# Graph attention kernel: layer-norm statistics moved from VectorE's bn_stats and bn_aggr to an accumulated sum and a ScalarE pass of squares

### Which function is being tuned?

```python
mask = rel_edges == 0
for k in range(L):                       # L = 2
    q = jnp.einsum('bnd,fd->bnf', x, Wq[k]) + bq[k]
    kk = jnp.einsum('bnd,fd->bnf', x, Wk[k]) + bk[k]
    scores = jnp.einsum('bof,bif->boi', q, kk) / SCALE
    scores = jnp.where(mask, -10000000000.0, scores)
    attn = jax.nn.softmax(scores, axis=2)
    attn = jnp.where(mask, 0.0, attn)
    ctx = jnp.einsum('boi,bid->bod', attn, x)
    ctx = jnp.einsum('bnd,ed->bne', ctx, Wc[k])
    x = layer_norm(x + ctx, ln_g[k], ln_b[k])
```

### What was edited?

VectorE's pass that makes y also accumulates its row sum. ScalarE turns the sum into the negated mean, and then squares y plus that negated mean with the row sum accumulated; both stand in its program after the Exp of the step and before the projections' copies, with a wait on a semaphore of its own between the two. `bn_stats` and `bn_aggr` are gone. GpSimd makes variance plus epsilon from the summed squares in one `tensor_scalar`, and adds the negated mean where it subtracted the mean; the last two tiles' pass on VectorE does the same.

```diff
@@ -146,8 +146,10 @@
         has_edge = sb("has_edge", [P, RING])
         weight = sb("weight", [P, RING])
         y = sb("y", [P, RING, D])
-        stats = sb("stats", [P, RING, 6])
-        moments = sb("moments", [P, RING, 2])
+        y_sum = sb("y_sum", [P, RING])
+        minus_mean = sb("minus_mean", [P, RING])
+        squares = sb("squares", [P, D])
+        spread_sum = sb("spread_sum", [P, RING])
         var_eps = sb("var_eps", [P, 1])
         rstd = sb("rstd", [P, 1])
         last_var_eps = sb("last_var_eps", [P, 2])
@@ -192,7 +194,7 @@
         inverted = sem("inverted")
         weighted = sem("weighted")
         y_made = sem("y_made")
-        stats_made = sem("stats_made")
+        mean_made = sem("mean_made")
         moments_made = sem("moments_made")
         norm_step = sem("norm_step")
         last_var_made = sem("last_var_made")
@@ -419,13 +421,13 @@
 
                 done = p * (STEPS * 5) + 5 * u
                 pool.wait_ge(moments_made, p * STEPS + (u + 1))
-                nc.gpsimd.tensor_tensor(var_eps[:, :], moments[:, r, 1:2], eps[:, :],
-                                        ALU.add).then_inc(norm_step, 1)
+                nc.gpsimd.tensor_scalar(var_eps[:, :], spread_sum[:, r:r + 1], 1.0 / D, EPS,
+                                        ALU.mult, ALU.add).then_inc(norm_step, 1)
                 pool.wait_ge(norm_step, done + 1)
                 nc.gpsimd.tensor_tensor(rstd[:, :], var_eps[:, :], minus_half[:, :],
                                         ALU.pow).then_inc(norm_step, 1)
-                nc.gpsimd.tensor_tensor(centred[:, :], y[:, r, :], moments[:, r, 0:1].to_broadcast([P, D]),
-                                        ALU.subtract).then_inc(norm_step, 1)
+                nc.gpsimd.tensor_tensor(centred[:, :], y[:, r, :], minus_mean[:, r:r + 1].to_broadcast([P, D]),
+                                        ALU.add).then_inc(norm_step, 1)
                 pool.wait_ge(norm_step, done + 3)
                 nc.gpsimd.tensor_tensor(normed[:, :], centred[:, :], rstd[:, :].to_broadcast([P, D]),
                                         ALU.mult).then_inc(norm_step, 1)
@@ -445,8 +447,9 @@
             for i in range(2):
                 u = STEPS - 2 + i
                 pool.wait_ge(moments_made, (PAIRS - 1) * STEPS + u + 1)
-                nc.gpsimd.tensor_tensor(last_var_eps[:, i:i + 1], moments[:, u % RING, 1:2], eps[:, :],
-                                        ALU.add).then_inc(last_var_made, 1)
+                r = u % RING
+                nc.gpsimd.tensor_scalar(last_var_eps[:, i:i + 1], spread_sum[:, r:r + 1], 1.0 / D, EPS,
+                                        ALU.mult, ALU.add).then_inc(last_var_made, 1)
                 pool.wait_ge(last_var_made, i + 1)
                 nc.gpsimd.tensor_tensor(last_rstd[:, i:i + 1], last_var_eps[:, i:i + 1], minus_half[:, :],
                                         ALU.pow).then_inc(last_rstd_made, 1)
@@ -485,6 +488,16 @@
                     nc.scalar.activation(probs_ps[:, :], masked_scores[:, :], ACT.Exp,
                                          bias=neg_max[:, r:r + 1], scale=-1.0,
                                          accum_out=row_sum[:, r:r + 1]).then_inc(probs_made, 1)
+                u = g - LAG - 1
+                if exists(p, last, u):
+
+                    r = u % RING
+                    act.wait_ge(y_made, p * STEPS + (u + 1))
+                    nc.scalar.activation(minus_mean[:, r:r + 1], y_sum[:, r:r + 1], ACT.Identity,
+                                         scale=-1.0 / D).then_inc(mean_made, 1)
+                    act.wait_ge(mean_made, p * STEPS + (u + 1))
+                    nc.scalar.activation(squares[:, :], y[:, r, :], ACT.Square, bias=minus_mean[:, r:r + 1],
+                                         accum_out=spread_sum[:, r:r + 1]).then_inc(moments_made, 1)
                 projections(p, groups_of(last, g))
                 if exists(p, last, g):
 
@@ -623,26 +636,18 @@
                     nc.vector.scalar_tensor_tensor(out=y[:, r, :], in0=ctx_ps[u % 2][:, 0:D],
                                                    scalar=weight[:, r:r + 1],
                                                    in1=nodes[node_set(p, u // TILES)][:, u % TILES, :],
-                                                   op0=ALU.mult, op1=ALU.add).then_inc(y_made, 1)
+                                                   op0=ALU.mult, op1=ALU.add,
+                                                   accum_out=y_sum[:, r:r + 1]).then_inc(y_made, 1)
                 if exists(p, last, v):
 
                     r = v % RING
                     dve.wait_ge(inverted, 2 * (p * STEPS + v) + 2)
                     nc.vector.tensor_tensor(weight[:, r:r + 1], inverse[:, r:r + 1], has_edge[:, r:r + 1],
                                             ALU.mult).then_inc(weighted, 1)
-                if exists(p, last, u):
-                    r = u % RING
-                    dve.wait_ge(y_made, p * STEPS + (u + 1))
-                    nc.vector.bn_stats(stats[:, r, :], y[:, r, :]).then_inc(stats_made, 1)
-
                 if s == 0:
                     make_penalty(nc.vector, dve.wait_ge, p, 2 * t + 1, penalties)
                 if s in (3, 4) and not last:
                     make_penalty(nc.vector, dve.wait_ge, p, 2 * TILES + TILES * (s - 3) + t, penalties)
-                if exists(p, last, u):
-                    r = u % RING
-                    dve.wait_ge(stats_made, p * STEPS + (u + 1))
-                    nc.vector.bn_aggr(moments[:, r, :], stats[:, r, :]).then_inc(moments_made, 1)
                 for of, side, j in peaks_in(p, last, g):
                     chunk_peak(of, side, j)
                 for graph in laid_in(p, last, g):
@@ -689,8 +694,8 @@
                 r, t = (STEPS - 2 + i) % RING, TILES - 2 + i
 
                 dve.wait_ge(last_rstd_made, i + 1)
-                nc.vector.tensor_scalar(y[:, r, :], y[:, r, :], moments[:, r, 0:1], last_rstd[:, i:i + 1],
-                                        ALU.subtract, ALU.mult).then_inc(last_norm_step, 1)
+                nc.vector.tensor_scalar(y[:, r, :], y[:, r, :], minus_mean[:, r:r + 1], last_rstd[:, i:i + 1],
+                                        ALU.add, ALU.mult).then_inc(last_norm_step, 1)
 
                 dve.wait_ge(vectors_in, 32)
                 dve.wait_ge(last_norm_step, 2 * i + 1)
```

### What did one profiled run look like?

How to read it: one execution, slowest core, us unless ns; L and a number is a source line. 1 busy time by engine, 2 the same in 40 slices (tenths; PEclk the granted TensorE clock), 3 DMA queues, 4 the chain that set the end, 5 groups by cost and what they waited for, 6 DMA issues and landing times.

```text
span 770.1 us, 14766 instructions
## 1 busy us (share of the span) xinstructions
PE 738.0 (96%) x5278; PEld 634.9 (82%) x5278; DVE 664.6 (86%) x1500; ACT 386.2 (50%) x582; POOL 463.3 (60%) x780
## 2 busy tenths in 40 slices
PE   7797999999999999999999999999999999999994
PEld 6676888887888888888888888888788888888873
DVE  4988789988999888998899988998899988888775
ACT  3445454544555545555455455454445454554541
POOL 4358866555666665655565656655566656565676
PEclk8999999999999999999999999999999999999999
DMA  8499695547997679454999588654699854546664
GB/s 296 112 256 209 130 191 129 109 98 169 226 228 169 129 193 191 83 112 94 236 218 219 112 180 186 130 109 98 153 234 226 172 108 83 106 88 103 130 137 97
DMA packets 295817, 120.31 MB, mean 156 GB/s; under 512 B 270016, under 2 KB 287424, under 8 KB 295744
## 3 DMA queue, kind: packets, MB, share of 16 engines
q1 hardware_dynamic: 295520, 118.84, 72.7%
q0 software_dynamic: 224, 0.53, 0.3%
HBM read 43.52 MB, written 8.39 MB: 67 GB/s over the span
## 4 chain that ended last, share of the span: by engine, by line
PE 67%; DVE 8%; DMA 7%; issue 6%; ACT 5%; POOL 4%; SPq 3%; DVEq 0%; ACTq 0%; POOLq 0%
PE proj_ps L709 17%; PE ctx_ps L809 10%; PE ctx_ps L811 10%; PE ctx_ps L810 10%; PE scores_ps L788 5%; PE scores_ps L789 5%; PE scores_ps L791 5%; DMA landing<-halves 4%; PE proj_ps L751 3%; DVE masked_scores L601 3%; ACT halves L495 3%; SPq L323 2%; DVE halves L663 2%; POOL penalty L252 1%; DMA adj_in<-in_adj 1%
## 5 line engine op out<-in xcount | busy, mean ns | idle before, releaser
L485 ACT ACTIVATE probs_ps<-masked_scores,neg_max 128x1024 f32<-128x1024 f32 x128 | 143.1, 1118 | 340.1 <-DVE neg_max L601 340.1
L809 PE MATMUL ctx_ps<-z,landing 128*128 128x256 f16 x1024 | 280.6, 274 | 3.5 <-DVE y L623 1.8
L811 PE MATMUL ctx_ps<-z,landing 128*128 128x256 f16 x1024 | 280.0, 273 | 0.0
L810 PE MATMUL ctx_ps<-z,landing 128*128 128x256 f16 x1024 | 279.9, 273 | 0.0
L663 DVE SCALAR_TENSOR_TENSOR halves<-probs_ps,halves 128x1024 f16<-128x1024 f32 x128 | 156.7, 1224 | 25.3 <-ACT halves L495 22.4
L601 DVE CUSTOM_DVE_ANT_0 masked_scores<-scores_ps,penalty 128x1024 f32<-128x1024 f32 x128 | 156.3, 1221 | 15.0 <-PE scores_ps L791 6.4
L422 POOL TENSOR_TENSOR var_eps<-moments,eps 128x1 f32<-128x1 f32 x126 | 23.9, 189 | 227.1 <-DVE moments L645 227.0
L495 ACT ACTIVATE halves<-probs_ps 128x1024 f16<-128x1024 f32 x128 | 130.0, 1016 | 8.0 <-DMA landing<-halves 7.6
L809 PEld LDWEIGHTS ctx_ps<-z,landing 128*128 128x128 f16 x1024 | 100.3, 98 | 28.6 <-issue 15.2
L788 PE MATMUL scores_ps<-k_high,q_high 128*128 128x512 f32 x256 | 111.6, 436 | 2.6 <-DVE neg_max L601 2.6
L811 PEld LDWEIGHTS ctx_ps<-z,landing 128*128 128x128 f16 x1024 | 100.5, 98 | 11.8
(11 more groups left out here) (100 smaller groups left out, 1219.6 us busy)
## 6 DMA issues: line engine op xcount, KB each, us to landing
adj_in<-in_adj SPq DMA_DIRECT2D x64, 512.0 KB, 4.7
nodes<-in_x SPq DMA_DIRECT2D x32, 256.0 KB, 3.7
out<-nodes SPq DMA_DIRECT2D x32, 256.0 KB, 4.7
landing<-halves SPq DMA_TRANSPOSE x128, 4.5
landing<-in_L_gnn_Wc SPq DMA_DIRECT2D x2, 256.0 KB, 7.7
landing<-in_L_gnn_Wq SPq DMA_DIRECT2D x2, 128.0 KB, 5.5
landing<-in_L_gnn_Wk SPq DMA_DIRECT2D x2, 128.0 KB, 6.2
gain<-in_L_gnn_ln_g POOLq DMA_DIRECT2D x1, 256.0 KB, 6.3
```

Source lines behind the costliest of these rows:

```text
L485: nc.scalar.activation(probs_ps[:, :], masked_scores[:, :], ACT.Exp, bias=neg_max[:, r:r + 1], scale=-1.0, accum_out=row_sum[:, r:r + 1]). ...
L809: nc.tensor.matmul(ps, high, zz[:, i, 0, :], start=i == 0, stop=False)
L810: nc.tensor.matmul(ps, high, zz[:, i, 1, :], start=False, stop=False)
L811: done = nc.tensor.matmul(ps, low, zz[:, i, 0, :], start=False, stop=i == TILES - 1)
```

### How long did it take before?

| | |
|---|---|
| median of 3 runs (lowest to highest) | 771.82 us (770.2 to 774.39) |
| the profiled execution, its own time | 771.89 us |
| its span | 770.1 us |
| TensorE busy | 738.0 us (96%) |
| VectorE busy | 664.6 us (86%) |
| ScalarE busy | 386.2 us (50%) |
| GpSimd busy | 463.3 us (60%) |
| `bn_stats` (L636), 128 times | 54.7 us, 427 ns each |
| `bn_aggr` (L645), 128 times | 22.9 us, 179 ns each |
| y (L623), 128 times | 60.8 us, 475 ns each |
| ScalarE idle before Exp (L485), released by VectorE's maximum | 340.1 us |
| mean granted TensorE clock | 0.991 |

### What was expected?

TensorE and a serial softmax loop were taken to bound the kernel almost equally; 0.74 us added less 0.22 slack gives 0.52 us over 128 steps, about 65 us on 771.8: 837 us, range 818 to 858.

### Faster or slower?

New time over old: 1.0765, so slower.

The changed kernel takes 831.40 us (median of 4 runs, 830.51 to 833.18), the kernel before beside it 772.01: a ratio of 1.0765, 95% interval 1.0742 to 1.0789, or 59.4 us more.

The account below looks back on a forecast made before the run.

Parts of the forecast that it names:

- What sets the pace: TensorE, busy 96% of the span, and the serial softmax loop pace the kernel at almost the same rate.
- What the removal is worth: Taking 427 + 179 ns per tile off VectorE shortens nothing on the loop, since VectorE then waited for ScalarE.
- What the addition costs: Two ScalarE passes between Exp and the projection casts add 0.20 + 0.05 + 0.46 + 0.03 = 0.74 us per step.
- What the slack takes off: 0.13 us before masking plus about 0.09 of VectorE pass overlap: 0.22 us of a 5.38 us step.
- The sum: Each of 128 steps grows by 0.52 us: 67 us, about 65 after the first steps; 771.8 becomes 837 us.
- the number of steps that pay: All 128 steps grow by 0.52 us each, minus a few us in the first steps.
- TensorE's new waiting: After the change TensorE waits about half a microsecond a step.
- The way to end not slower: TensorE's queue alone sets the pace and ScalarE's idleness before Exp absorbs the passes: 770 us; chance of same 0.03.

### Why was the prediction right?

The main cause is this: the change put 0.73 us of new ScalarE work per step into a serial loop (Exp, projection copies and cast on ScalarE, then low half and masking on VectorE, then the next Exp) that in most steps had only about 0.22 us of slack against TensorE, which set the pace. A typical step went from 5.38 to 5.89 us and one with two projection groups from 5.88 to 6.38. With the same passes moved behind the cast, the kernel took 772.75 us, as before (772.17); with them added in the loop to the kernel before, which kept its own statistics, it took 830.91.

- **What sets the pace.** The prediction had TensorE and the softmax loop at nearly the same rate. It held: afterwards the chain that ended last has 2% on TensorE where it had 67%, and TensorE's longest waits are for VectorE's low halves (32.0 us for xT).
- **What the removal is worth.** The prediction gave the 427 + 179 ns that `bn_stats` and `bn_aggr` took on VectorE no value, since both ran while ScalarE worked. With VectorE's side of the change alone the kernel took 771.13 us, about 1 us less (ratio 0.9979, interval 0.9964 to 0.9995), while VectorE's busy time fell by 66 us and its waits for ScalarE grew. With `bn_stats` and `bn_aggr` kept beside the new passes it took 830.91, no more than the whole change with 831.40.
- **What the addition costs.** The forecast was 0.74 us a step, the timeline shows 0.73. The negated mean and ScalarE's wait for it were put at 0.25 and took 0.22; the 0.05 for the wait in that sum had no row behind it, and 0.03 us lie between the two passes. The squares and the reading of the accumulator were put at 0.49 and took 0.51. The squares pass alone lasts 511 ns on average. The Trainium skill ("ScalarE: Activation LUTs", section "What ACT_TABLE_LOAD costs") gives 280 ns plus 0.833 ns per element for a pass with a per-partition bias, an estimate of 493 ns for 256 elements; the trace is 18 ns above it.
- **What the slack takes off.** The forecast was 0.22 us for every step, and in the typical step it was 0.22 (2.65 to 2.43 us from the cast to the next Exp; 5.38 us against the 5.16 of the steps in which the loop set the pace even before). With the squares left out, so that only 0.22 us were added, the kernel took 778.93 us, where a cost in proportion to ScalarE's added time would have given about 790.
- **The sum.** Forecast 837 us, 65 above the kernel before; measured 831.4, 59.4 above. The term that was too large is the number of steps that pay. It was put at all 128, less a few microseconds. Up to the tenth step's Exp nothing was lost: it starts at 82.85 us where it started at 83.85, because in this stretch TensorE waits for the first normalized nodes (3.17 us after, 3.22 before), and GpSimd comes to the norm only after its last early penalty (at 67.02 us, before at 68.13), which waited for adjacency rows from memory. From that Exp to the end of the span it was 686.25 us and is 745.75, so 59.5 more. Between that Exp and the last lie 118 steps. 81 of them were 5.33 to 5.46 us long or, with two projection groups, 5.83 to 5.89, with TensorE setting the pace; they pay 0.50 us on average, 40.4 together. The 20 that had no slack (5.15 to 5.17 and 5.64 to 5.66 us) pay all 0.73, together 14.7 where 0.52 each would have been 10.4. The last five, without projections, pay 2.9. The 12 others pay 0.4 together where 0.52 each would have been 6.2: in the third step of three of the fourth stages ScalarE's cast waited 2.12, 2.35 and 2.47 us for the DMA that transposes the probabilities, and now waits 0.89, 0.95 and 0.78, so these steps got 0.50 to 0.96 us shorter. What is left, 1.2 us, lies behind the last Exp. That the forecast came within 6 us is thus in part luck: one slack for all steps counted too little for some and too much for others.
- **TensorE's new waiting** was put at about half a microsecond a step. Its idle time rose from 32.1 to 79.1 us, 0.37 a step; its busy time rose by 11.5 us as well, with the same 5278 matmuls, and why was not tested.
- **The way to end not slower**, TensorE's queue running so far ahead that the idleness of ScalarE absorbs the passes, did not happen: the idle time before Exp is the answer time of VectorE, and it shrank only by the slack.

### What carries over to other kernels?

Where two cycles run at almost the same rate, work out for each the shortest possible round, and charge new work against the slack of the cycle that it enters, not against the idle share of its engine: ScalarE was 50% idle, and 0.73 us of work cost 0.51 because it came between two links of a serial loop. The same work placed after the last instruction that another engine waits for was free. Then look for steps that a third thing holds up: the three in which ScalarE waited for a DMA paid nothing. Taking work off an engine that waits inside such a loop mostly lengthened its wait: 66 us less work on VectorE bought about 1 us.

### What did the runs show of the hardware?

With ScalarE's two statistics passes moved behind the cast, GpSimd's norm ran later in the step, and VectorE's 128x1 product `weight` took 424 ns on average instead of 163 in the changed kernel. First its timeline in that run, then GpSimd's:

```profile
466.54 0.65 DVE L645 TENSOR_TENSOR weight<-inverse,has_edge 128x1 f32<-128x1 f32 x1
...
471.99 0.54 DVE L645 TENSOR_TENSOR weight<-inverse,has_edge 128x1 f32<-128x1 f32 x1
```

```profile
466.44 0.72 POOL L435 TENSOR_TENSOR centred<-normed,gain 128x256 f32<-128x256 f32 x1
...
471.79 0.73 POOL L435 TENSOR_TENSOR centred<-normed,gain 128x256 f32<-128x256 f32 x1
```

In both steps `weight` ends within 0.03 us of the end of GpSimd's pass (467.19 and 467.16; 472.53 and 472.52): a VectorE pass with two SBUF inputs, started while this 128x256 GpSimd pass with two inputs was under way, finished only with it. In this trace 76 of the 128 `weight` passes start during it; they last 595 ns on average and end 0.01 to 0.03 us behind it. The 26 that start during no GpSimd pass last 154 ns. The Trainium skill ("GPSIMD Engine Reference", section "1. Specifications") says that GpSimd shares its SBUF interfaces with VectorE and that they contend when a VectorE instruction has two SBUF inputs; the rows agree, with about 0.4 us lost a time. It cost nothing here, since VectorE then waited for ScalarE anyway (0.74 us before the next pass); no run tried it where VectorE had no wait to give.

Exp, Identity and Square ran in one loop with a single table load in the whole trace (1.28 us, at the start), so the mixture of functions needed no further load.
